# Reading two weight matrices with two consecutive rows per partition in a four-layer graph network kernel

## The diff under test

Partition p held rows p and 128 + p of wq and wk; it now holds rows 2p and 2p + 1, which lie side by side in memory. A partition's piece grows from 1028 (wq) and 1024 bytes (wk) to 2056 and 2048. The contraction over the rows then goes over even rows and odd rows. The key bias meets wq in `bias_column`, so it is wanted in the same order: it is read a second time from `small_dram`, by two loads from ScalarE's queue, into `bk_pairs`. These loads gather single 4-byte values: each covers 64 partitions with 2 values each. The bias product waits for them in place of `small`.

```diff
+        bk_pairs = sb("bk_pairs", [P, FB])
...
+        def row_pairs(w):
+            return w.rearrange("(p a) n -> p a n", a=FB)
+
...
             load_x(sp, 0)
-            sp.dma_start(wq_raw[:], halves(Wq_bq_d)).then_inc(qk_loaded, 16)
-            sp.dma_start(wk_raw[:], halves(Wk_d)).then_inc(qk_loaded, 16)
+            sp.dma_start(wq_raw[:], row_pairs(Wq_bq_d)).then_inc(qk_loaded, 16)
+            sp.dma_start(wk_raw[:], row_pairs(Wk_d)).then_inc(qk_loaded, 16)
             load_x(sp, 1)
...
             act.dma_start(small[:], small_d).then_inc(small_loaded, 16)
+            for half in range(FB):
+                src = small_d[:, FB + half:FB + half + 1].rearrange("(p a) n -> p a n", a=FB)
+                act.dma_start(bk_pairs[half * P // FB:(half + 1) * P // FB].unsqueeze(2), src,
+                              allow_slow_non_contiguous=True).then_inc(bk_loaded, 16)
...
             def bias_column(fb):
 
-                pe.wait_ge(small_loaded, 16)
+                pe.wait_ge(bk_loaded, 16 * FB)
                 pe.wait_ge(qk_loaded, 16 * N_QK)
                 for ob in range(FB):
-                    last = mm(ps[:, COLUMN_BANK, fb:fb + 1], wq_raw[:, ob, blk(fb)], bk_raw[:, ob:ob + 1],
+                    last = mm(ps[:, COLUMN_BANK, fb:fb + 1], wq_raw[:, ob, blk(fb)], bk_pairs[:, ob:ob + 1],
                               start=False, stop=ob == 1, skip_group_check=True)
```

More of the change, by code:

```diff
@@ L178, in gnn_program @@
         neg_done = sem("neg_done")
-        bias_done, cols_pe = sem("bias_done"), sem("cols_pe")
+        bias_done, cols_pe, bk_loaded = sem("bias_done"), sem("cols_pe"), sem("bk_loaded")
         cols_done, wvc_done, s0_done = sem("cols_done"), sem("wvc_done"), sem("s0_done")
```

## The program it belongs to

```python
h = jnp.maximum(_layernorm(x, axis=-1), 0.0)           # x: (8, 1024, 256)
x = x + _L0_gnn_ref(h, adj, Wq_w, Wq_b, Wk_w, Wk_b, Wv_w, Wv_b)
...
def _L0_gnn_ref(x, adj, Wq_w, Wq_b, Wk_w, Wk_b, Wv_w, Wv_b):
    query = jnp.einsum('bnd,od->bno', x, Wq_w) + Wq_b
    keyt = jnp.einsum('bnd,od->bno', x, Wk_w) + Wk_b
    value = jnp.einsum('bnd,od->bno', x, Wv_w) + Wv_b
    weight = jnp.einsum('bqd,bkd->bqk', query, keyt)
    weight = adj * jnp.exp(weight)
    weight = weight / jnp.sum(weight, axis=2, keepdims=True)
    return jnp.einsum('bqk,bkd->bqd', weight, value)
```

## Baseline

| what | value |
|---|---|
| time, median of 3 runs | 205.24 us (204.92 to 205.28) |
| the profiled execution's own time | 203.67 us |
| its span, slowest core | 201.9 us (201.1 to 201.9 over the cores) |
| TensorE busy | 197.2 us, 98% of the span |
| VectorE, ScalarE, GpSimd busy | 131.2, 99.0, 60.6 us |
| granted TensorE clock | 0.998 to 1.000 on every core |
| DMA packets | 9456, 14.38 MB |
| chain that ended last | PE 94%, DMA 3% (wk_raw<-wk_dram) |

### Its profile

How to read it: one execution, slowest core, us unless ns; L and a number is a source line. 1 busy time by engine, 2 the same in 40 slices (tenths; PEclk the granted TensorE clock), 3 DMA queues, 4 the chain that set the end, 5 groups by cost and what they waited for, 6 DMA issues and landing times.

```text
span 201.9 us, 3523 instructions; the slowest of 8 cores (201.1 to 201.9 us)
## 1 busy us (share of the span) xinstructions
PE 197.2 (98%) x1286; PEld 180.3 (89%) x1286; DVE 131.2 (65%) x315; ACT 99.0 (49%) x218; POOL 60.6 (30%) x118
## 2 busy tenths in 40 slices
PE   7999999999999999999999999999999999999993
PEld 7899889999889898888989999999889999988893
DVE  3478769677894956337762215998569899430972
ACT  2348964655677704223662320368799986030000
POOL 2223191000282007936189401754000000077000
PEclk9999999999999999999999999999999999999999
DMA  5999602200000861990040035000121000000051
GB/s 132 263 284 284 212 0 52 56 0 0 3 2 0 177 216 26 227 247 22 3 104 0 3 55 153 0 5 0 52 37 19 0 5 0 0 3 0 0 156 52
DMA packets 9456, 14.38 MB, mean 71 GB/s; under 512 B 728, under 2 KB 4448, under 8 KB 9440
## 3 DMA queue, kind: packets, MB, share of 16 engines
q1 hardware_dynamic: 9296, 14.16, 26.7%
q10 hardware_dynamic: 144, 0.01, 0.0%
HBM read 13.11 MB, written 1.05 MB: 70 GB/s over the span
## 4 chain that ended last, share of the span: by engine, by line
PE 94%; DMA 3%; DVE 0%; SPq 0%; issue 0%
PE ps L959 27%; PE ps L961 27%; PE ps L960 27%; PE ps L1052 6%; PE ps L1054 3%; DMA wk_raw<-wk_dram 3%; PE ps L980 3%; PE ps L926 1%; PE ps L952 0%; PE ps L934 0%; DVE u L811 0%; SPq L349 0%; SPq L289 0%; DVE x L819 0%; PE ps L920 0%
## 5 line engine op out<-in xcount | busy, mean ns | idle before, releaser
L493 ACT ACTIVATE h<-x,nmr,rstd 128x256 f32<-128x256 f32 x24 | 14.5, 610 | 25.9 <-POOL nmr L380 25.8
L376 POOL TENSOR_SCALAR ve<-mv 128x1 f32<-128x1 f32 x24 | 5.6, 234 | 63.2 <-DVE mv L675 62.0
L959 PE MATMUL ps<-r,a_hi 128*128 128x258 f32 (+1 forms) x72 | 20.8, 290 | 0.0
L961 PE MATMUL ps<-r,a_lo 128*128 128x258 f32 (+1 forms) x72 | 20.3, 282 | 0.0
L960 PE MATMUL ps<-r,a_hi 128*128 128x256 f32 x72 | 20.3, 282 | 0.0
L1052 PE MATMUL ps<-r,a_hi 128*128 128x512 f32 x56 | 19.6, 393 | 0.0
L961 PE MATMUL ps<-r,p_lo 128*128 128x258 f32 x64 | 18.1, 283 | 0.0
L959 PE MATMUL ps<-r_hi,a_hi 128*128 128x258 f32 x64 | 18.1, 283 | 0.0
L960 PE MATMUL ps<-r_lo,a_hi 128*128 128x256 f32 x64 | 18.1, 283 | 0.0
L959 PE MATMUL ps<-r,p_hi 128*128 128x258 f32 x64 | 18.1, 282 | 0.0
L961 PE MATMUL ps<-r_hi,a_lo 128*128 128x258 f32 x64 | 18.0, 282 | 0.0
(11 more groups left out here) (152 smaller groups left out, 617.2 us busy)
## 6 DMA issues: line engine op xcount, KB each, us to landing
adj_in<-adjT_dram SPq DMA_DIRECT2D x13, 512.0 KB, 9.3
x_in<-x_dram SPq DMA_DIRECT2D x4, 256.0 KB, 6.7
adj_x<-adjT_dram SPq DMA_DIRECT2D x2, 512.0 KB, 9.8
wk_raw<-wk_dram SPq DMA_DIRECT2D x2, 256.0 KB, 6.8
w_raw<-w_dram SPq DMA_DIRECT2D x1, 512.0 KB, 6.0
wk_raw<-wk_dram SPq DMA_DIRECT2D x1, 512.0 KB, 7.8
adj_m<-adjT_dram SPq DMA_DIRECT2D x1, 512.0 KB, 11.6
si<-si_row SPq DMA_DIRECT2D x2, 256.0 KB, 4.5
```

The source lines that it names most:

```text
L376: gp.tensor_scalar(ve[:, j:j + 1], mv[:, j, 1:2], LN_EPS, 1.0, ALU.add, ALU.mult).then_inc(ve_done, 1)
L493: sc.activation(h[:, (q - 1) % HRING], src[:, j], ACT.Relu, bias=nmr[:, j:j + 1], scale=rstd[:, j:j + 1]).then_inc(h_done, 1)
L959: mm(out, a_hi_, b_hi, start=first, stop=False)
L961: return mm(out, a_lo_, b_hi, start=False, stop=last)
```

## Timing with the edit

The kernel needs nearly the same time, 0.38% more.

The changed kernel takes 205.69 us (204.89 to 207.03, 20 runs) against 205.21 us for the kernel before beside it: a ratio of 1.0038, 95% interval 1.0022 to 1.0053. It is slower: the ratio stands for 0.8 us (its interval for 0.5 to 1.1 us), and the two medians lie 0.5 us apart. Either is a little outside the forecast band of 0.2%.

A forecast was written before the change was run, and what follows sets the result against it. TensorE, busy 197.2 of 201.9 us, was taken as the bound, with no work removed. Earlier wk less the added loads gave a gain of 0 - 0.2 us, from at most 0.37 us: 205.05 us, range 204.5 to 206.0.

The forecast's parts named there:

- the forecast band of 0.2%: Whole kernel: time within 0.2% of the kernel before, chance 0.60; faster by more 0.19, slower by more 0.21.
- That wk would land earlier: Load of wk at the start: fewer packets for wq and wk, net landing 0.1 to 0.4 us earlier.
- The bound of 0.37 us: TensorE's idle time before the first product of wk and wq, ended by wk's load: gain 0.37 us at most.
- That the bias columns would be there in time: New bias column loads: landing at about 5 us, far ahead of the bias product at 10.44.
- The price of the 4-byte pieces: Two added loads: 288 more packets at the small load's 11 ns each, 0.2 us of each engine.
- The prediction's own way to a slower end: Piecewise loads beside wq and wk cost 72 ns a packet, 1.3 us; wk about 0.9 us later, time 206.1 us.
- the second step that failed: Early loads: the chain of waits hangs on wk, issued at 1.71 and landed 6.38 us later, at 8.09.
- The slack for the second quarter of x: Next normalised block done at 11.79, its transposes start at 12.14: 0.35 us of slack; the gain holds only while it is ready.
- The clock, which the prediction took as given: TensorE throughout: granted clock of 1.0, so only its idle time or its work can move the end.

## Afterwards

### Why the prediction was wrong

**Main cause.** The change made the kernel slower (ratio 1.0038, which is 0.8 us), because of the two loads that read the key bias in pieces of 4 bytes, and not because of the row pairs. They delay the larger loads beside and behind them, and TensorE waits for these: its idle time from 10 to 14 us rose from 0.05 to 0.30 us on average over the cores. With the row pairs and the bias laid out by the host, so without these loads, the kernel took 0.9974 of the time before (0.9950 to 0.9997). The statistics on the second quarter of x then start at 8.52 us on average over the cores, against 8.72 before and 9.10 after the change; wv3, the load issued behind that quarter, lands 6.56 us after its issue, against 6.80 and 7.47. With two loads of one row each in place of the 4-byte ones the kernel stayed at 0.9978 of the time before; with the 4-byte loads issued twice it rose to 1.0069, on the same chip. The 4-byte loads without the row pairs gave 1.0024, an interval of 0.9996 to 1.0052.

**That wk would land earlier, and that this could give TensorE 0.37 us at most: right in direction, but TensorE gained nothing there.** wk landed 5.66 us after its issue before and 5.35 after, 0.3 us sooner, within the 0.1 to 0.4 us given; but means of single executions scatter by as much (5.64 us in a kernel with the same loads). TensorE's idle time from 6 to 10 us stayed as it was, 0.32 us before and 0.33 after. The bound of 0.37 us was one core's wait; three of the eight cores waited for wk at all. The row pairs alone shortened the span of the cores at full clock by 0.28 us.

**That the bias columns would be there in time: right, though late by their own estimate.** They were put at 5 us; on core 2 they landed 5.8 us after their issue, near 7 us. The bias product there ran at 9.60 without a wait for them.

**The price of the 4-byte pieces: here the prediction failed.** It took 11 ns for each of 288 packets, from the share of time that the small load's queue shows, so 0.2 us of each engine. The changed kernel's own queue row repeats that figure: 2.2% of sixteen engines over 12 us is 4.2 us, 10 ns for each of 432. But by what they did to the loads beside them they cost some two to five times as much. As an estimate, the delay of a load times 16 engines over the number of packets added gives a price. Between the kernel with row pairs alone and the changed one, wv3 lands 0.91 us later: 0.91 x 16 / 288 = 51 ns a packet. On the second quarter of x it is 0.58 us, or 32 ns. Between the kernel before and the one with the 4-byte loads alone it is 0.35 and 0.43 us, or 19 and 24 ns. With the loads doubled, 1.55 us on wv3 beside the two one-row loads, for about 576 packets, is 43 ns, and 0.66 us on x is 18 ns. The prediction's own way to a slower end used 72 ns and gave 206.1 us, nearer than 205.05. That was luck in part: it had wk land 0.9 us later, and wk did not.

The Trainium skill, page "DMA: Bandwidth & Descriptors", section "Rules for kernel authors", says that an access without a contiguous last dimension becomes one descriptor per element. The trace agrees nearly to the number: 288 more packets for 256 values. The same page, section "Issuing engines are not separate DMA queues", says that loads issued from different engines run on the same sixteen DMA engines and interleave. The trace agrees here too: loads issued from ScalarE delayed those of the sync engine.

**Where the delay falls: the second step that failed.** The prediction followed one load, wk, because the chain of waits named it. With the row pairs, the 4-byte loads left wk where it was (5.30 us with row pairs alone, 5.35 with both) and put their delay on the loads issued behind it. Without the row pairs wk came later too, 5.92 us against 5.66 before, and TensorE's idle time from 6 to 10 us rose to 0.76 us. The slack for the second quarter of x, 0.35 us between the normalised block and the transposes that read it, was read on one core; on core 2 of the kernel before, TensorE already waited 0.34 us for the same block.

**The clock, which the prediction took as given.** The prediction's sum took a grant of 1.0 on every core. On some cores the granted clock begins to fall to 0.5 (1.2 GHz) between 11.6 and 14.4 us, and that costs 1.7 us on most of them; in the changed kernel such cores span 203.42 us and not 201.74, and 85 of 160 cores did so. In the kernel before, 43 of 256 did on one chip and 50 of 184 on a second. Most drops come behind idle stretches: over the 64 cores of the eight profiled executions, TensorE was idle for at least 0.2 us between 10 and 14 us on 29, and 18 of these lost their clock; of the other 35 one did. That one, in the changed kernel with four more warm-up matmuls, had been idle for 0.03 us since 6 us. The kernel before with nothing changed but the second quarter of x issued behind wv3 shows that late x is enough for it: 36 of 72 cores low, ratio 1.0061.

The clock is an amplifier and not the whole of the loss. The 4-byte loads alone, compared on one chip, took 0.32 us on the cores at full clock (201.69 against 201.37 us) and 0.34 us on the low ones (203.39 against 203.05), and they raised the low ones from 43 of 256 to 28 of 80. The slowest core of an execution was 0.46 us longer on average (203.43 against 202.97), so by these figures some two thirds of it are later data and the rest more low cores, an estimate from ten executions. The time is that of the slowest of eight cores, and one low core is enough: in the kernel before, 27 of 32 executions had one and took 204.95 us on average, the other five 203.71; after the change all 20 had one. That is a likely reason why the time did not follow when four more warm-up matmuls in the changed kernel brought the low cores down to 22 of 96: all twelve executions had one, and the ratio stayed at 1.0045. They are also work of 0.24 us each, so that run does not price the clock. How the 0.8 us of the change itself divide is not settled: of the kernel before only one execution's cores were recorded beside it, and a chip alone moves the cores at full clock by 0.4 us (201.37 and 201.79 us in the kernel before).

The page "TensorE: Matmul & The Clock Gate" of the Trainium skill, section "What's actually happening", describes the clock as throttled by default and released by activity. The traces agree for the most part, 18 of the 19 drops going with idle time as counted above; core 3 of the changed kernel, which waited 0.66 us up to 10.41, kept its clock, so idle time makes the drop likely, and it is neither sufficient nor, by the one exception, necessary.

### What to carry to other kernels

A second, element-wise read of a few hundred values can cost more than it lets another load save: count its packets, price them by what neighbouring loads lose (some 20 to 50 ns each here) and not by the queue's own share, and let the host lay out such a vector where it can. When a load is made faster or one is added, look at every load issued behind it and at its slack on all cores, not at the one that the chain names. On eight cores a short idle stretch of TensorE can cost 1.7 us of clock on the core where it happens, and the slowest core sets the time.

### What the runs showed of the hardware

- 288 packets that move 1 KB of data delay a 256 KB load beside them by 0.35 to 0.9 us, by means over eight cores of single executions, while the profile puts 10 ns on each.
- Cores of one execution differ: with 0.2 us or more of idle time of TensorE between 10 and 14 us, 18 of 29 cores fell to half clock, at a price of 1.7 us on most; with less, 1 of 35.
- Twice as much per partition in one piece (2056 and 2048 bytes for 1028 and 1024) went with a shorter load of wk: 5.30 us against 5.66 when nothing else was added, and 5.35 against 5.92 beside the 4-byte loads. With two one-row loads beside it, it took 5.65 us, so the size of the gain is not settled.
